# Values stored by token, scores by head and query, and the mask work spread over four units

### What is the reference?

```python
def reference(x, ctx, bias, mask, g_xattn, g_ffn, Wq, Wk, Wv, Wo, c1_w, c2_w, w1, w2t):
    # x, ctx: (32, 64, 512); bias: (32, 32, 64, 64); mask: (32, 64, 64) bool; 32 heads of 128
    xn = layernorm(x)
    q = (xn @ Wq).reshape(b, lq, h, dh)
    k = (ctx @ Wk).reshape(b, lk, h, dh)
    v = (ctx @ Wv).reshape(b, lk, h, dh)
    score = einsum('bqhd,bkhd->bhqk', q, k) / sqrt(128) + bias
    score = where(mask[:, None], score, -inf)
    probs = where(mask[:, None], softmax(score, axis=-1), 0)
    attn = einsum('bhqk,bkhd->bqhd', probs, v).reshape(b, lq, h * dh) @ Wo
    x = x + tanh(g_xattn) * attn
    xf = layernorm(x)                       # (2048, 512) rows
    inter = xf @ c1_w.T @ c2_w.T            # rank 16 -> 1792
    idx = argmax of each block of 32 columns of inter (56 per row)
    hid = relu(w1[idx] . xf)
    return x + tanh(g_ffn) * sum_k hid_k * w2t[idx_k]
```

### What was edited?

The value tensor in device memory is laid out by token, and a group's values are loaded by one DMA with 16 KB for each partition. The partitions of `v` hold the keys of two batch entries, as the store left them, where before they held heads. The partitions of scores and probabilities hold two heads' queries where they held two batch entries' queries, so bias and mask get another order (made on the host) and the mask is read in two forms. The factor for rows without any key moves from the probabilities to the last sum, multiplied into the gate. The mask's four operations go to units 88 to 91 in place of unit 88.

```diff
--- before.py
+++ after.py
@@ -131,7 +131,7 @@
 
     q_d = nc.dram_tensor("q_t", [ITERS, P, HG, 2, TB], F32, kind="Internal").ap()
     k_d = nc.dram_tensor("k_t", [ITERS, P, HG, 2, TB], F32, kind="Internal").ap()
-    v_d = nc.dram_tensor("v_by_head", [ITERS, PPH, P, 2, 2, DH], F32, kind="Internal").ap()
+    v_d = nc.dram_tensor("v_by_token", [ITERS, P, PPH, 2, 2 * DH], F32, kind="Internal").ap()
     xn_d = nc.dram_tensor("xn_t", [HALVES, 2, P, 2, CH, 256], F32, kind="Internal").ap()
     x1_d = nc.dram_tensor("x1", [PAIRS, P, D], F32, kind="Internal").ap()
 
@@ -151,7 +151,7 @@
 
 
         ident = at("ident", [P, P], F32, 0)
-        mask_add = at("mask_add", [P, PAIRS, S], BF16, 0.5)
+        mask_add = [at(f"mask_add{i}", [P, PPH, 2, S], BF16, (204, 0.5)[i]) for i in range(HALVES)]
         small = [2560]
 
         def tiny(name, shape, dt, size):
@@ -172,6 +172,7 @@
         rsum = [tiny(f"rowsum{i}", [P, HG], F32, 16) for i in range(2)]
         rinv = [tiny(f"rowinv{i}", [P, HG], F32, 16) for i in range(2)]
         valid = tiny("row_has_key", [P, PAIRS], F32, 64)
+        gate_valid = tiny("gate_if_key", [P, PAIRS], F32, 64)
         m1 = tiny("block_max", [P, NBLK], F32, 224)
         m2 = tiny("block_first", [P, NBLK], BF16, 112)
         assert small[0] <= 4096
@@ -194,7 +195,8 @@
         lnx = at("ln_x", [P, D], F32, 200)
         lnxn = at("ln_xn", [P, D], F32, 202)
         lnxo = at("ln_xn_t", [P, CH, P], F32, 204)
-        mask_in = at("mask_in", [P, PAIRS, S], U8, 206)
+        mask_in = [at(f"mask_in{i}", [P, PPH, 2, S], U8, (206, 205)[i]) for i in range(HALVES)]
+        mask_rows = at("mask_by_row", [P, PAIRS, S], U8, 204)
         xplain = [at(f"tokens_b12_{n}", [P, 2, TB], F32R, 192 + 4 * k) for k, n in enumerate(("hi", "lo"))]
         wplain = [[at(f"wkq_a21_{i}_{n}", [P, 2, P], F32R, 200 + 2 * i + k) for k, n in enumerate(("hi", "lo"))]
                   for i in range(PLAIN)]
@@ -202,12 +204,12 @@
 
         kt = [at(f"kt{i}", [P, HG, 2 * TB], F32, (4, 60)[i]) for i in range(2)]
         qt = [at(f"qt{i}", [P, HG, 2 * TB], F32, (20, 76)[i]) for i in range(2)]
-        v = [at(f"v{i}", [P, PPH, 2, 2, DH], F32, (36, 92)[i]) for i in range(2)]
+        v = [at(f"v{i}", [P, PPH, HG, DH], F32, (36, 92)[i]) for i in range(2)]
         bias_in = [at(f"bias_in{i}", [P, PPH, HG * S], F32, (52, 108)[i]) for i in range(2)]
         wo_s = [[at(f"wo{i}_{n}", [P, HG, D], F32R, (144, 116)[i] + 8 * k) for k, n in enumerate(("hi", "lo"))]
                 for i in range(2)]
         raw = [at(f"raw{i}", [P, PIECE], F32, (200, 132)[i]) for i in range(2)]
-        pt = at("probs_t", [P, 2, 2, 2, S], F32, 170)
+        pt = at("probs_t", [P, 2, HG, S], F32, 170)
         sc = [at(f"scores{i}", [P, HG, S], F32, 168 + i) for i in range(2)]
         xres = [at(f"x_tile{i}", [P, D], F32, 172 + 2 * i) for i in range(2)]
         acc = at("attn_sum", [P, PPH, D], F32, 176)
@@ -473,7 +475,7 @@
                 sp.wait_ge(ready, n + 1)
                 if kind == "v":
                     t = 4 * j + 2 * (u % 2)
-                    dst = v_d[half * G + u // 2, t:t + 2, :, i].rearrange("t q h d -> q t (h d)")
+                    dst = v_d[half * G + u // 2, :, t:t + 2, i, :]
                     sp.dma_start(dst, o[:, :].rearrange("q (t e) -> q t e", t=2)).then_inc(o_out[c][n % 2], 16)
                 else:
                     d = (k_d if kind == "k" else q_d)[half * G + u // 2]
@@ -516,11 +518,8 @@
             def load_v(it):
                 if it >= 2:
                     sp.wait_ge(pe_pv, PPH * (it - 1))
-                for h in range(2):
-                    for i in range(2):
-                        sp.dma_start(v[it % 2][h * S:(h + 1) * S, :, :, i, :].rearrange("k p b d -> k (p b) d"),
-                                     v_d[it][:, :, i, h, :].rearrange("p (b k) d -> k (p b) d", b=2))\
-                            .then_inc(v_in[it % 2], 16)
+                sp.dma_start(v[it % 2][:, :, :, :], v_d[it].rearrange("q t i e -> q t (i e)"))\
+                    .then_inc(v_in[it % 2], 16)
 
             def load_piece(n):
                 kind, i, cols = PIECES[n][:3]
@@ -592,7 +591,14 @@
                 if n == 83:
                     load_wo_first(0)
                     sp.dma_start(gate_in[:, :], gates).then_inc(gate_sem, 16)
-                    sp.dma_start(mask_in[:, :, :], mask).then_inc(mask_sem, 16)
+                    sp.wait_ge(xn_out, 16 * PAIRS)
+                    sp.dma_start(mask_rows[:, :, :], mask[:, 0:PAIRS * S].rearrange("p (t k) -> p t k", k=S))\
+                        .then_inc(mask_sem, 16)
+                    for i in range(HALVES):
+                        o = (i + 1) * PAIRS * S
+                        sp.dma_start(mask_in[i][:, :, :, :],
+                                     mask[:, o:o + PAIRS * S].rearrange("p (t b k) -> p t b k", b=2, k=S))\
+                            .then_inc(mask_sem, 16)
                 if n == 86:
                     load_wo_first(1)
                 if n:
@@ -700,13 +706,12 @@
             def do_bm(s):
                 it, p = divmod(s, PPH)
                 if s == 0:
-                    pool.wait_ge(dve_mask, 2)
+                    pool.wait_ge(dve_mask, 4)
                 if p == 0:
                     pool.wait_ge(*loaded(bias_sem, it))
-                tile = PPH * (it // G) + p
-                b = bias_in[it % 2][:, p, :].rearrange("p (h k) -> p h k", h=HG)
-                pool.tensor_tensor(b, b, mask_add[:, tile, :].unsqueeze(1).broadcast_to([P, HG, S]), ALU.add)\
-                    .then_inc(pool_bm, 1)
+                b = bias_in[it % 2][:, p, :].rearrange("p (r k) -> p r k", r=2)
+                m = mask_add[it // G][:, p, :, :].rearrange("p b k -> p (b k)")
+                pool.tensor_tensor(b, b, m.unsqueeze(1).broadcast_to([P, 2, 2 * S]), ALU.add).then_inc(pool_bm, 1)
 
             def do_lo(n):
                 kind, i, cols = PIECES[n][:3]
@@ -836,7 +841,7 @@
                     act.wait_ge(pool_wlo, 2 * len(JOBS))
                 else:
                     act.wait_ge(pe_pv, 2 * d)
-                act.activation(pt[:, :, :, :, :].rearrange("p a r b q -> p (a r b q)"),
+                act.activation(pt[:, :, :, :].rearrange("p a h q -> p (a h q)"),
                                bank[PT_BANK[d % 2]][:, :], ACT.Copy).then_inc(act_pt, 1)
 
             def chi(d, h):
@@ -845,8 +850,8 @@
                     act.wait_ge(dve_c12, NU)
                 elif d >= 2:
                     act.wait_ge(pe_wo, 2 * d - 2)
-                hi = cxo[d % 2][0][:, :, :, :].rearrange("p a (r h) t -> p h a r t", h=2)[:, h]
-                act.activation(hi, bank[PV_BANK[h]][:, :].rearrange("p (a r t) -> p a r t", a=2, r=2),
+                hi = cxo[d % 2][0][:, :, :, h * S:(h + 1) * S]
+                act.activation(hi, bank[PV_BANK[h]][:, :].rearrange("p (a h q) -> p a h q", a=2, q=S),
                                ACT.Copy).then_inc(act_chi, 1)
 
             hi_part(0, 0)
@@ -887,7 +892,7 @@
                         act.wait_ge(xn_out, 16 * t)
                     act.activation(lnxo[:, :, :], bank[7][:, :].rearrange("p (c t) -> p c t", c=CH), ACT.Copy)\
                         .then_inc(act_xo, 1)
-                if n == 90:
+                if n == 86:
                     act.wait_ge(gate_sem, 16)
                     act.activation(gate[:, :], gate_in[:, :], ACT.Tanh).then_inc(act_gate, 1)
 
@@ -1078,13 +1083,23 @@
                         elif m == 3 and k == 0:
                             token_lo(i, sub, 2)
 
-            def masks():
-                for q in range(4):
-                    sign_done[0] = link(dve.memset(less_hi[q * 32:(q + 1) * 32, :], -float(q % 2)))
-                dve.wait_ge(mask_sem, 16)
-                dve.tensor_scalar(mask_add[:, :, :], mask_in[:, :, :], -MASKED, MASKED, ALU.mult, ALU.add)\
-                    .then_inc(dve_mask, 1)
-                dve.tensor_reduce(valid[:, :], mask_in[:, :, :], AX.X, ALU.max).then_inc(dve_mask, 1)
+            def masks(step_):
+                if step_ == 0:
+                    for q in range(4):
+                        sign_done[0] = link(dve.memset(less_hi[q * 32:(q + 1) * 32, :], -float(q % 2)))
+                    dve.wait_ge(mask_sem, 48)
+                    dve.tensor_reduce(valid[:, :], mask_rows[:, :, :], AX.X, ALU.max).then_inc(dve_mask, 1)
+                elif step_ == 1:
+                    dve.tensor_scalar(mask_add[1][:, :, :, :], mask_in[1][:, :, :, :], -MASKED, MASKED,
+                                      ALU.mult, ALU.add).then_inc(dve_mask, 1)
+                elif step_ == 2:
+                    dve.wait_ge(dve_mask, 2)
+                    dve.tensor_scalar(mask_add[0][:, :, :, :], mask_in[0][:, :, :, :], -MASKED, MASKED,
+                                      ALU.mult, ALU.add).then_inc(dve_mask, 1)
+                else:
+                    dve.wait_ge(act_gate, 1)
```

(65 more changed lines are left out.)

### Where does the old version spend its time?

The page is one execution under the profiler, slowest core; times in us unless marked ns, Lnnn a source line. Parts: engine busy times, 40 slices in busy tenths (PEclk is TensorE's granted clock), DMA queues, the critical chain, the costliest instruction groups (busy, mean ns, idle before and its releaser), DMA issues. The chain is left out here.

```text
span 1889.6 us, 37889 instructions
## 1 busy us (share of the span) xinstructions
PE 1853.8 (98%) x15304; PEld 1595.0 (84%) x15304; DVE 1094.8 (58%) x1748; ACT 698.7 (37%) x1773; POOL 958.9 (51%) x762
## 2 busy tenths in 40 slices
PE   8999999999999999999989999999999979999999
PEld 7899988899998888888878888888888768888887
DVE  5334466333345455334357777777778877777673
ACT  4223333332333333333345555555555432222221
POOL 5666688766668788778723332323323442111110
PEclk9999999999999999999999999999999989999999
DMA  5455565644455555467769988799985530000000
GB/s 180 165 179 173 193 204 189 206 156 149 148 190 188 187 181 172 164 220 247 209 214 319 289 272 233 232 330 270 293 258 161 157 98 23 23 23 29 25 16 17
DMA packets 185597, 329.88 MB, mean 175 GB/s; under 512 B 11856, under 2 KB 118480, under 8 KB 176464
## 3 DMA queue, kind: packets, MB, share of 16 engines
q1 hardware_dynamic: 185424, 327.47, 55.3%
HBM read 214.17 MB, written 113.25 MB: 173 GB/s over the span
## 5 line engine op out<-in xcount | busy, mean ns | idle before, releaser
L1411 PE MATMUL bank<-tokens_hi,wkq_hi 128*128 128x512 f32 x888 | 346.9, 391 | 4.6 <-DVE tokens_lo L1014 3.0
L686 POOL TENSOR_TENSOR wkq_lo<-raw_wkq,wkq_hi 128x768 fp32r<-128x768 f32 x126 | 284.3, 2276 | 121.6 <-ACT wkq_hi L792 121.4
L1413 PE MATMUL bank<-tokens_hi,wkq_lo 128*128 128x512 f32 x888 | 345.6, 389 | 0.0
L1412 PE MATMUL bank<-tokens_lo,wkq_hi 128*128 128x512 f32 x888 | 345.6, 389 | 0.0
L1411 PE MATMUL bank<-wv_s_hi,tokens_hi 128*128 128x256 f32 x896 | 255.6, 285 | 3.7 <-POOL wv_s_lo L686 3.7
L1413 PE MATMUL bank<-wv_s_hi,tokens_lo 128*128 128x256 f32 x896 | 254.7, 284 | 0.0
L1412 PE MATMUL bank<-wv_s_lo,tokens_hi 128*128 128x256 f32 x896 | 254.7, 284 | 0.0
L1411 PE MATMUL bank<-wo_hi,attn_t_hi 128*128 128x512 f32 x512 | 206.1, 403 | 2.3 <-DVE attn_t_lo L1191 2.3
L1411 PEld LDWEIGHTS bank<-tokens_hi,wkq_hi 128*128 128x128 f32 x888 | 166.7, 188 | 40.4 <-issue 4.4
L1413 PE MATMUL bank<-wo_hi,attn_t_lo 128*128 128x512 f32 x512 | 200.0, 391 | 0.0
L1412 PE MATMUL bank<-wo_lo,attn_t_hi 128*128 128x512 f32 x512 | 199.5, 390 | 0.0
(11 more groups left out here) (145 smaller groups left out, 3731.9 us busy)
## 6 DMA issues: line engine op xcount, KB each, us to landing
k_t<-c SPq DMA_DIRECT2D x128, 256.0 KB, 2.4
v_by_head<-c SPq DMA_DIRECT2D x128, 256.0 KB, 2.2
q_t<-c SPq DMA_DIRECT2D x128, 256.0 KB, 2.3
kt<-k_t SPq DMA_DIRECT2D x16, 2048.0 KB, 11.0
qt<-q_t SPq DMA_DIRECT2D x16, 2048.0 KB, 15.1
v<-v_by_head SPq DMA_DIRECT2D x64, 512.0 KB, 11.2
raw_wkq<-in_wk SPq DMA_DIRECT2D x32, 512.0 KB, 4.0
raw_wv<-in_wv SPq DMA_DIRECT2D x16, 1024.0 KB, 5.5
```

Of the source, the lines that this page charges most:

```text
L686: pool.tensor_tensor(lo, job_raw(r)[:, a:b, :], hi.bitcast(F32), ALU.subtract)\
L1411: pe.matmul(o, a[0], b[0], start=first_mm, stop=False, skip_group_check=not grouped)
L1412: pe.matmul(o, a[0], b[1], start=False, stop=False, skip_group_check=not grouped)
L1413: return pe.matmul(o, a[1], b[0], start=False, stop=last_mm, skip_group_check=not grouped)
```

### How fast was the old version?

| | before |
|---|---|
| median of 3 runs | 1,893.13 us |
| the profiled execution | 1,891.43 us |
| its span | 1,889.6 us |
| TensorE matmul busy (PE) | 1,853.8 us (98%) |
| TensorE weight loads (PEld) | 1,595.0 us (84%) |
| VectorE (DVE) | 1,094.8 us (58%) |
| GpSimd (POOL) | 958.9 us (51%) |
| ScalarE (ACT) | 698.7 us (37%) |
| DMA packets, moved | 185,597, 329.88 MB |
| DMA packets under 2 KB | 118,480 |

### What was expected?

TensorE was taken to set the pace in the attention stage, not DMA bandwidth. Removable waits (1.2 us, 0.7 us, part of 2.6 us) were taken as about 2 us off 1,893.1, giving 1,891 us, 8 times in 10 between 1,886 and 1,895.

### What happened to the run time?

The kernel needs nearly the same time, 0.14% less.

The changed kernel takes 1,890.20 us, the median of 22 runs (1,887.84 to 1,891.87), against 1,892.78 us for the kernel before in 22 runs beside it (1,890.47 to 1,895.00). The ratio is 0.9986, with a 95% interval of 0.9980 to 0.9993: faster by 0.14%. The profiled execution took 1,890.36 us, its span is 1,888.5 us.

What follows compares the result with a forecast made beforehand.

Steps and rivals of the forecast that it cites:

- TensorE's work does not change: Attention stage: same number and shapes of score and value matmuls, 56.4 and 56.9 us in 400 us.
- The value loads are prefetched about six slots ahead: Attention stage: value loads, four of 512 KB per group becoming one, come early, so their landing time is off the path.
- The three waits of the sum: Waits of TensorE that less DMA traffic and a shorter VectorE chain could remove: 1.2 us, 0.7 us, part of 2.6 us.
- The stall between 1,240 and 1,260 us: Attention stage: the only stretch with TensorE idle, 1.2 us, which the change could remove.
- The 0.7 us wait for the probability product: TensorE's whole-run wait on VectorE's product (520 ns each), which loses one factor; the wait could be removed.
- The 2.6 us before a score matmul: TensorE's wait before a score matmul, which may be a load; part of it could be removed.
- The way to slower: Strided value-bank copies or late mask work delay VectorE some 0.04 us in 128 slots, ending near 1,898 us; slower 0.10.

### Why was the prediction right, and where its sum was wrong?

**The main cause.** The kernel got faster because its value loads take less of the DMA engines' time. With the changed computation left as it is and the value loads alone made slow again (four DMAs per group, runs of 512 bytes, 64 partitions each), the kernel took 1,892.52 us, 1.0004 times the kernel before (0.9995 to 1.0013); with the same short runs spread over all 128 partitions it took 1,890.72 and 1,891.06 us, both 0.9988 times the kernel before (0.9980 to 0.9997). The DMA engines' time from 1,000 to 1,400 us was 93.7% in the first and 79.5% and 79.7% in the other two; the kernel before has 93.9%, the changed one 70.8%.

**The forecast of the time held.** 1,891 us was predicted, between 1,886 and 1,895, most likely within 0.2%; 1,890.20 us was measured, a ratio of 0.9986. That about 2 us would be gained was the right size (2.6 us), but most of the terms it was added up from were the wrong ones, so it came to the right size in large part by luck. The changed kernel, timed a second time, took 1,891.39 us, 0.9995 of the kernel before (0.9986 to 1.0004): the gain is near 2 us and no better known than that.

**TensorE's work does not change: right.** Score and value matmuls took 56.4 and 56.9 us in 400 us before and after. In the projection stage, from about 70 to 960 us, all nine traces run alike within 0.1 us.

**The value loads are prefetched about six slots ahead, so their landing is not on the path: right by itself, and the step that failed.** No matmul was seen to wait for values in the kernel before. From this, and from as many matmuls in a stretch with full DMA engines as in one with empty ones (324 and 306 in 20 us), the prediction concluded that DMA bandwidth is not what the stage waits for and that DMA time saved counts for no more than a stall or two. The counts could not show that: in the same two stretches the changed kernel has 351 and 273, all of them without idle time. What the prediction missed is that loads of one queue delay the others. At the handover from the projections to the attention, the raw output weights and the keys, queries, bias and values of the second group of four heads (group 1) are issued within 4 us, the values last, 0.7 us behind the bias. With slow value loads the bias lands 18.7 to 20.1 us after its issue, with the changed ones 17.8 and 18.0. TensorE then waits 0.9 to 1.5 us for the first probabilities that need it, in three of the four traces where the slow value load was issued with the others. In the fourth, the trace the prediction was read from, no such wait shows; there TensorE had just run 3.4 us at half clock, and that it came late itself is our reading. The hint was there on VectorE, whose scores waited for that bias:

```profile
DVE scores L1098 <- POOL bias_in L708: 4.2, 1, 4.2
```

Holding only this value load back in the kernel before brought the bias to 17.7 us and took the wait away; the time was 1,891.81 us, a ratio of 0.9994 (0.9985 to 1.0003), not clear of noise.

**Waits inside the value blocks.** Four of five traces with DMA engines at 93% have waits of 0.2 to 1.3 us in the middle of a block of value matmuls between 1,000 and 1,480 us, 0.7 to 1.7 us together, at places where the program waits for nothing; none of the four at 71 to 80% has one. The records point to TensorE's own instructions, which are loaded by DMA too (queue 8, kind instruction: 122 packets of 16 KB in each trace, one for every 257 of TensorE's recorded instructions). Counted over those instructions, all six waits lie at whole multiples of 256 from each other, within one, as the first instructions of packets would. At each of them the latest such packet had landed only 1.2 to 1.6 us before. In the four traces at 71 to 80% the packet of the same number lands at least 3.0 us ahead, at every such place between 1,000 and 1,480 us. In the other five no place with more than 1.6 us shows a wait, while four places with 1.4 to 1.6 us show none either. No run held back the instruction packets alone, so that a late instruction load is the cause is a strong reading, not shown by an experiment.

**The three waits of the sum.** The stall between 1,240 and 1,260 us (1.2 us) was to go: it is still there at 1.6 us, with VectorE waiting 4.8 us for a tile of `x` just before it. The 0.7 us wait for the probability product is not a second term, for it lies inside that stall, which the sum so counted twice in part (start us, us, work, idle before it and its releaser, in the kernel before):

```profile
1249.06 1.16 PE L1513 MATMUL bank<-probs_t,v 64*64 64x64 f32 x64 [0.55 <-DVE attn_t_lo L1191]
1251.96 0.66 PE L1492 MATMUL bank<-ident,scores 128*128 128x128 f32 x4 [0.65 <-DVE scores L1112]
```

After the change it is 0.6 us, although the product went from 520 to 455 ns; with the factor moved into the gate alone, the kernel took 1,893.43 us, no gain. The 2.6 us before a score matmul was taken for a load in part, and it is one: the queries of group 1, which land 16.7 us after their issue before and 16.2 us after. But whether it reads 2.6 or 0.8 us goes with where the half-clock stretch falls: in a second trace of the changed kernel, with that stretch behind the wait as in the kernel before, it was 2.3 us. With the stretch at the same place the wait hardly differs: 2.6 and 2.3 us behind it, and ahead of it 0.5 to 1.3 us with slow value loads against 0.8 to 1.0 us with fast ones.

**How the terms add up.** From the 301st matmul (at about 70 us) to the last, four traces with slow value loads (before twice, factor alone, half of the partitions) take 0.0, 2.2, 0.4 and 0.4 us more than the first trace of before, a mean of 0.7; the four of the fast loads take 1.8, 0.3, 2.7 and 1.8 us less, a mean of 1.6. The difference is 2.4 us, near the 2.6 us between the medians. The run with the one load held back, 0.1 us above the first trace of before, is left out. Of the 2.4 us, 1.2 us are gained by 997 us, in the handover; 0.4 us are lost again in the stall between 1,240 and 1,260 us; 1.1 us are gained between 1,260 and 1,480 us, where the waits inside the value blocks stand; and the last 0.4 us after that, which is not put down to any wait here. The first 70 us differ by up to 2.5 us from trace to trace, whatever the kernel. The single pair of profiled spans (1,889.6 and 1,888.5 us) therefore shows only 1.1 us of the gain.

**The way to slower did not come about.** The strided copies out of the value banks take 594 ns on ScalarE before and after, the subtraction behind them 686 and 685 ns on VectorE, and no wait of TensorE belongs to the mask work in the four late units.

### What carries over to other kernels?

A load that nobody waits for still has a price when others stand in the same queue: look at what lands late beside it, above all where a new stage fetches all its operands at once. Let one DMA fill all 128 partitions; here that mattered more than the length of the runs. A wait in the middle of a block, where the program waits for nothing, may be for the program itself: its instructions are loaded by DMA too. And where a difference is a thousandth, read several traces of the same kernel before a wait is put into the sum: the wait of 2.6 us here was mostly a matter of where the clock fell, and the one that counted did not show in the first trace.

### What did the runs show of the hardware?

- A packet of 512 bytes took 47 ns on average when each DMA filled 64 partitions, and 30 ns when it filled 128, whether the rows in device memory lay 2 KB or 256 KB apart. The Trainium skill ("SBUF — State Buffer", section "Door 1: The DMA port swizzle") says that partitions 0 to 63 reach only half of the 16 ports. Its section "Can I just issue two DMAs to hit both halves?" says that two DMAs to the two halves do not make up for it. The traces agree in direction: 47 / 30 = 1.6 times the time per packet.
- The 3.4 us at 1.2 GHz near the handover followed the 2.3 us that TensorE sat idle before the first output projection in seven of nine traces, and the wait for the queries of group 1 (2.6 and 2.3 us) in the other two, one of them of each kernel. When it comes ahead of that wait, the wait shrinks to between 0.5 and 1.3 us, and the changed kernel stands 1.6 us further on at 1,000 us than with the stretch behind the wait; the kernel before gains only 0.2 us by it, since its wait for the bias then comes.
